# Attention scores, maxima and expert biases of a two layer decoder as products over all 128 rows

### Which function is being tuned?

```python
# layer 0, self attention: 16 heads of 32
q, k = apply_rope(q), apply_rope(k)
scores = einsum('bqhd,bkhd->bhqk', q, k) / sqrt(32) + causal
attn = softmax(scores);  out = einsum('bhqk,bkhd->bqhd', attn, v) @ wo
# layer 0, experts: 8, top 2
gate_up = einsum('th,ehj->etj', h, gate_up_proj) + gate_up_proj_bias[:, None, :]
expert_out = einsum('eti,eih->eth', act, down_proj) + down_proj_bias[:, None, :]
# layer 1, self attention: 16 query heads of 64, 4 key and value heads
sim = einsum('bihd,bjhd->bhij', q, k) + causal
```

### Which lines change?

The unused rows 96 to 127 of QS and KS are zeroed by ScalarE at the start, and the maxima and scores of the first self attention read all 128 rows. Rows 96 and 97 of QS, which hold the maxima of an earlier head pair, are zeroed by one more transfer with each stack from the fifth head pair on. The second product of the second self attention takes 128 rows: the low part of the keys is stacked twice, by four transfers in place of two. The one-hot and the biases of the experts take 128 rows, of which the one-hot's rows from 16 on are zero.

```diff
-        BIAS, BIAS_RAW = QS[0:16, 4:7, :], PB[0:16, 0:3, :]
+        BIAS, BIAS_RAW = QS[:, 4:7, :], PB[:, 0:3, :]
-        HOT = QS[0:16, 7, 0:2 * P].rearrange("p (b n) -> p b n", b=2)
+        HOT = QS[:, 7, 0:2 * P].rearrange("p (b n) -> p b n", b=2)
-        K1A, K1B, Q1S = QS[:, 0:4, :], QS[0:64, 4:8, :], KS[:, 0:4, :]
+        K1A, K1B, Q1S = QS[:, 0:4, :], QS[:, 4:8, :], KS[:, 0:4, :]
...
+            if x >= 4:
+
+                sp.dma_start(QS[96:98, s0:s0 + 2, :].rearrange("r j (h t) -> r (j h) t", h=2).bitcast(F32),
+                             idle_rows[0:2, :].bitcast(F32).unsqueeze(1).broadcast_to([2, 4, 256])).then_inc(
+                                 *mark(f"stack{x % 4}", x, 16))
...
+                if x == 0:
+                    pe.wait_ge(*when("key_rows", 1))
...
-                pe.matmul(ps[:, first:first + n], QS[0:96, slot(x, jj), i * P:n], KS[0:96, slot(x, jj), 0:n], start=True,
-                          stop=False)
+                pe.matmul(ps[:, first:first + n], QS[:, slot(x, jj), i * P:n], KS[:, slot(x, jj), 0:n], start=True, stop=False)
...
-                if x == 0:
-                    pe.wait_ge(*when("key_rows", 0))
...
-                pe.matmul(ps[:, cols], KS[0:98, slot(x, jj), k], QS[0:98, slot(x, jj), q], start=True, stop=False)
+                pe.matmul(ps[:, cols], KS[:, slot(x, jj), k], QS[:, slot(x, jj), q], start=True, stop=False)
...
-            v.scalar_tensor_tensor(out=BIAS, in0=BIAS_RAW, scalar=hot16[0:16, 0:1], in1=BIAS.bitcast(F32),
+            v.scalar_tensor_tensor(out=BIAS, in0=BIAS_RAW, scalar=hot16[:, 0:1], in1=BIAS.bitcast(F32),
...
-            act.activation(HOT[:, b % 2, :], ones[0:16, 0:1].broadcast_to([16, P]), ACT.Copy,
-                           scale=hot16[0:16, 1 + b:2 + b]).then_inc(*mark("hot", b))
+            act.activation(HOT[:, b % 2, :], ones[:, 0:1].broadcast_to([P, P]), ACT.Copy,
+                           scale=hot16[:, 1 + b:2 + b]).then_inc(*mark("hot", b))
...
-            pe.matmul(ps, Q1S[0:64, g, q], K1B[:, g, :], start=False, stop=False)
+            pe.matmul(ps, Q1S[:, g, q], K1B[:, g, :], start=False, stop=False)
...
-            pe.wait_ge(*when("k1_stack", 5))
+            pe.wait_ge(*when("k1_stack", 7))
...
-            for half in range(2):
-                sp.dma_start(K1B[32 * half:32 * half + 32, :, :].bitcast(F32), rows(half, 1)).then_inc(
-                    *mark("k1_stack", 4 + half, 16))
+            for n in range(4):
+                sp.dma_start(K1B[32 * n:32 * n + 32, :, :].bitcast(F32), rows(n % 2, 1)).then_inc(
+                    *mark("k1_stack", 4 + n, 16))
...
+            act.wait_ge(*when("idle_rows", 0))
+            for t in (QS, KS):
+                ins = act.activation(t[96:P, :, :], idle_rows[96:P, :].unsqueeze(1).broadcast_to([32, 8, 512]), ACT.Copy)
+            ins.then_inc(*mark("low_rows", 0))
...
+            sp.wait_ge(*when("low_rows", 0))
             for r in range(2):
                 sp.dma_start(KS[96 + r:97 + r, :, :].bitcast(F32), ones[0:64, :]).then_inc(*mark("key_rows", r, 16))
```

### What did one profiled run look like?

How to read it: one execution, slowest core, us unless ns; L and a number is a source line. 1 busy time by engine, 2 the same in 40 slices (tenths; PEclk the granted TensorE clock), 3 DMA queues, 4 the chain that set the end, 5 groups by cost and what they waited for, 6 DMA issues and landing times.

```text
span 790.3 us, 9213 instructions; the slowest of 8 cores (771.3 to 790.3 us)
## 1 busy us (share of the span) xinstructions
PE 680.5 (86%) x3151; PEld 480.2 (61%) x3151; DVE 527.2 (67%) x822; ACT 338.3 (43%) x531; POOL 197.5 (25%) x145
## 2 busy tenths in 40 slices
PE   7968899999999896979999999505859994979998
PEld 3855455488888665657777776404724472868676
DVE  6784145556457776569989998466736459785484
ACT  1022246731215142457777776410224403756382
POOL 5732023121252216000034430060071006151000
PEclk8988579999999898989999999855976997999999
DMA  6477359320130335899999998560582433740642
GB/s 192 122 228 190 101 147 291 114 80 27 55 110 25 132 85 188 261 307 336 345 312 327 331 323 277 179 183 0 132 220 102 98 62 107 178 142 2 218 179 70
DMA packets 53038, 133.89 MB, mean 169 GB/s; under 512 B 6992, under 2 KB 26960, under 8 KB 43392
## 3 DMA queue, kind: packets, MB, share of 16 engines
q1 hardware_dynamic: 46528, 103.15, 43.5%
q0 software_dynamic: 4304, 26.22, 10.0%
q10 hardware_dynamic: 2160, 3.93, 1.3%
HBM read 112.41 MB, written 19.66 MB: 167 GB/s over the span
## 4 chain that ended last, share of the span: by engine, by line
PE 61%; DVE 12%; issue 10%; DMA 8%; POOL 5%; ACT 2%; SPq 2%; POOLq 0%; DVEq 0%; ACTq 0%
PE PSUM L443 34%; PE PSUM L460 5%; PE PSUM L762 5%; DMA RAW<-weights_in 3%; PE PSUM L725 2%; PE PSUM L750 2%; PE PSUM L2079 2%; POOL f_rows_in L1386 2%; PE PSUM L1468 1%; PE PSUM L2306 1%; DMA f_rows_out<-PB 1%; POOL QS L1396 1%; DMA QS<-MR 1%; DVE WR L418 1%; DVE XT L470 1%
## 5 line engine op out<-in xcount | busy, mean ns | idle before, releaser
L443 PE MATMUL PSUM<-WR,XT 128*128 128x512 f32 (+1 forms) x744 | 180.2, 394 | 7.3 <-DVE XT L470 6.4
L443 PEld LDWEIGHTS PSUM<-WR,XT 128*128 128x128 f32 x744 | 135.9, 192 | 39.4 <-issue 12.5
L432 POOL TENSOR_TENSOR WR<-RAW,WR 128x2048 fp32r<-128x2048 f32 (+1 forms) x21 | 71.4, 3410 | 79.3 <-DVE WR L418 78.9
L443 PE MATMUL PSUM<-WR,SRC 128*128 128x512 f32 x336 | 84.6, 406 | 3.7 <-DVE XT L470 2.9
L460 PE MATMUL PSUM<-ident,PB 128*128 128x128 f32 x300 | 48.5, 298 | 41.0 <-DVE PB L517 28.8
L443 PEld LDWEIGHTS PSUM<-WR,SRC 128*128 128x128 f32 x336 | 63.8, 195 | 18.1 <-issue 5.2
L460 PEld LDWEIGHTS PSUM<-ident,PB 128*128 128x128 f32 x300 | 35.7, 150 | 53.4 <-DVE PB L517 30.2
L807 DVE TENSOR_REDUCE nmx<-PSUM 128x1 f32<-128x384 f32 (+3 forms) x48 | 28.2, 600 | 49.3 <-PE PSUM L727 49.1
L465 ACT ACTIVATE XT<-PSUM 128x512 fp32r<-128x512 f32 x49 | 27.8, 597 | 64.6 <-PE PSUM L460 64.1
L443 PE MATMUL PSUM<-XT,WR 128*128 128x512 f32 x168 | 42.0, 412 | 4.7 <-issue 4.7
L762 PE MATMUL PSUM<-PB,VB 128*64 128x512 f32 (+3 forms) x128 | 44.3, 516 | 0.0
(11 more groups left out here) (289 smaller groups left out, 1279.6 us busy)
## 6 DMA issues: line engine op xcount, KB each, us to landing
RAW<-weights_in SPq DMA_DIRECT2D x36, 1024.0 KB, 7.8
Q<-weights_in SPq DMA_DIRECT2D x6, 1024.0 KB
CT<-ctxT_in SPq DMA_DIRECT2D x17, 256.0 KB, 4.2
AO<-weights_in SPq DMA_DIRECT2D x4, 1024.0 KB, 8.1
ROW<-weights_in SPq DMA_DIRECT2D x4, 1024.0 KB
f_rows_in<-idle_rows SPq DMA_DIRECT2D x2, 1920.0 KB, 10.5
QS<-f_rows_in SPq DMA_DIRECT2D x15, 256.0 KB, 9.5
f_rows_out<-PB ACTq DMA_DIRECT2D x15, 256.0 KB, 7.7
```

What stands on the lines that cost most here:

```text
L432: eng.tensor_tensor(dst, raw_place(chunk)[1][:, :, cols], hi, ALU.subtract).then_inc(*split_mark(lo_sem(chunk), chunk, part))
L443: ins = pe.matmul(dst, lhs(l, kb), rhs(r, kb), start=first and kb == 0 and n == 0, stop=last and kb == blocks - 1 and n == 2)
```

### What were the times without the change?

| what | before |
|---|---|
| time, median of 3 | 788.03 us (787.64 to 790.34) |
| the profiled execution: its time, span of its slowest core | 792.08 us, 790.3 us |
| TensorE busy on core 1 | 680.5 us (86%) |
| VectorE, ScalarE, GpSimd busy on core 1 | 527.2, 338.3, 197.5 us |
| copy of 128 x 2048 numbers on ScalarE (L425), mean of one | 1910 ns |
| first instruction of ScalarE | at 9.48 us |

### What happened to the run time?

The kernel now needs 1.5% less time.

| what | before | after |
|---|---|---|
| time, median, timed side by side (4 runs each) | 789.18 us | 777.66 us (775.08 to 779.60) |
| after / before | 1 | 0.9853, 95% interval 0.9819 to 0.9886 |
| profiled execution, slowest core | 790.3 us (core 1) | 775.7 us (core 2) |
| profiled execution, mean of the 8 spans | 779.8 us | 769.9 us |

One of the four executions of the kernel before (824.51 us) was in a slower state of the chip: it counts in the median of 789.18 us (788.03 us without it), while this ratio and those of the experiments leave such executions out.

What follows compares the result with a forecast made beforehand. TensorE was taken as the bound, on the slowest core by its half clock; 5 us from the first attention plus 3 us from the second, 8 us less small costs, net about 7 us, gave 781 us, range 774 to 789.5.

Steps and rivals of the forecast that it cites:

- The clock of the first attention: First self attention, core 1: with 128 rows the granted clock leaves 0.50 sooner, lifting some 15 of 22 us, worth 5 us.
- The products' own durations should not change with rows: TensorE products given more rows: each product lasts as long as before, so no cost or gain was counted.
- The second attention: Second self attention, core 1: about 12 us at clock 0.50, of which a sooner rise was counted as 3 us.
- The added transfers are short and off the chain: Transfers added by the change, counted as 10: a small cost, since nothing on the chain waits for them.
- The zeroing on ScalarE: Kernel start: zeroing two 32 x 4096 blocks takes some 7.6 us, and the first normalised tile may come 1 us late.
- near 777 us: Whole kernel: cores that were warm already ended there, so the maximum over cores can't fall much further.

### Why was the prediction right on the time, and where its steps failed?

The prediction gave 781 us with a range of 774 to 789.5; the kernel took 777.66 us. The range held it, and the direction was right. Its parts fared unevenly.

What made the kernel faster is two things. In the experts, 45 products of 16 rows no longer leave their weight loads exposed: this stage is 5.0 us shorter in the mean of the cores, the largest part of the 9.9 us by which their mean span fell. In the first attention the cores that had been slowest leave the low clock sooner: 5.2 us from the slowest core before to the slowest after.

**The clock of the first attention: right, and one of two main causes.** It said that with 128 rows TensorE's granted clock would leave 0.50 (1.2 GHz) sooner, for 5 us on the slowest core. Before, cores 1, 2 and 4 stayed at 0.50 from 84 to 100 us while TensorE was busy 4.00 of every 4.00 us; after, every core was at 1.00 (2.4 GHz) from 92 to 96 us. (The prediction had core 1 without a gap from 80 us on; it waited for a transfer until 81.3 us.) Over all kernels measured, 11 of 24 cores with products of 96 and 98 rows were below full clock at 92 to 96 us, and 0 of 40 with 128 rows. Of the cores whose clock fell between 71 and 82 us, it stayed at 0.50 for 7 to 27 us with 96 and 98 rows (19 cores), and for 3 to 10 us with 128 rows (23 cores): not only do fewer cores fall, those that do come back sooner. With only these products put back to 96 and 98 rows and all else kept, the kernel took 784.72 us, ratio 0.9903 (0.9840 to 0.9967) where the full change has 0.9853 (0.9819 to 0.9886), and the stage grew by 4.6 us in the mean of the cores; the two intervals overlap, and the two were timed on different chips, so it is the clocks and not the time that show this cause. From the slowest core before to the slowest after the stage fell by 5.2 us, in the mean of all cores by 1.8; over all kernels it is 86.0 us with 96 and 98 rows and 81.7 us with 128. The size was partly luck. The prediction priced the low clock with a step of 384 columns at half clock (2.99 us) against one of 512 columns at full clock (1.94 us); like against like it is 2.99 against 1.65 us, by which 15 us at half clock would be worth 6.7 us and not 5. The added rows hold zeros almost throughout, so zeros do the work here. The Trainium skill (TensorE: Matmul & The Clock Gate, section What's actually happening) puts the clock down to how busy the engine has been. The traces agree in so far as the falls read here came during or right after waits for transfers (a wait until 81.3 us on core 1 before, until 121.6 us on core 2 after). The same section has a busy engine at the higher level; here products of 96 and 98 rows ran 20 us without a gap at 0.50 (84 to 104 us on core 1 before), so being busy did not by itself bring the clock back.

**"The products' own durations should not change with rows": wrong, and this is the failed step that mattered.** In the experts and the second attention a product of 16, 32 or 64 rows among products of 128 took 497 to 502 ns at full clock, the same product over 96 or 128 rows 391 to 397 ns, and from its start to the next start were 0.42 against 0.23 us. Its weight load does not run under the product before it but begins when the product does, and the next load is exposed too. The experts have 45 such products: their stage went from 175.8 to 170.8 us, and in a kernel with only these at 16 rows again it was 175.0 us on its six undisturbed cores. This 5.0 us, in every core whatever its clock, is the other main cause, and the prediction gave the experts nothing. The clock has no part in it: TensorE was at 0.50 for 10.7 us of this stage before and 11.9 us after, in the mean of the cores. With the expert and second attention parts alone, and nothing of the first attention's, the kernel took 784.99 us, ratio 0.9929 (0.9875 to 0.9983). It could have been read beforehand: on core 5 of the kernel before, the profile's groups by form had 497 ns for 16 rows and 502 for 64 beside 399 for 128.

**The second attention: 3 us expected from its clock, for the most part the wrong reason.** Its stage fell by 3.8 us, and with only its second product at 64 rows again it was back at 45.6 us. Most of this is the exposed load again, sixteen times: from the start of the second product to the next start were 0.43 against 0.24 us at full clock and 0.73 against 0.43 us at half clock, together 3.1 to 4.7 us. The clock did rise sooner as well: of this stage TensorE was at 0.50 for 17.6 us before and 12.7 us after in the mean of the cores, and for 17.6 to 18.9 us in the three kernels with 64 rows against 12.7 to 14.3 us in the five with 128. How much of the 3.8 us that gave was not separated; the loads alone leave little. (No core was at full clock throughout, not even core 6 before, which the prediction took for one: the clock was 0.50 for 13.8 us of its second attention.)

**"The added transfers are short and off the chain": wrong for two of them.** The stretch between experts and second attention grew from 74.9 to 78.2 us. With the second product of the second attention over 64 rows again, it was 77.4 us with four loads of the low keys and 75.0 us with two. They stand in SyncE's queue ahead of the query stack that the first score waits for. So of the 3.8 us gained 3.3 were given back, and with this whole part undone the kernel took 775.53 us in one execution on another chip, no more than with it (775.08 to 779.60). The prediction also counted 10 added transfers; the trace has 6, four of zero rows and two of keys.

**The zeroing on ScalarE, 1 us expected: not seen.** The two copies took 3.61 and 3.60 us, near the 7.6 us expected together, but the first copy behind them (L465) began at 9.71 us on core 5 and at 10.01 us on the same core before. The 1.28 us load of ScalarE's table, which stood right ahead of that copy before (from 8.71 us on), now stands ahead of the zeroing. Core 5 after:

```profile
1.27 1.28 ACT L2636 ACT_TABLE_LOAD   x1 [1.27 <-DVE idle_rows L2607]
2.56 3.61 ACT L2636 ACTIVATE QS<-idle_rows 32x4096 fp32r<-32x4096 bf16 x1
6.08 3.60 ACT L2636 ACTIVATE KS<-idle_rows 32x4096 fp32r<-32x4096 bf16 x1
9.71 1.09 ACT L465 ACTIVATE XT<-PSUM 128x512 fp32r<-128x512 f32 x2
```

The first score came 2.2 us earlier, not later, in the mean of the cores. In a kernel without zeroing it came 1.4 us earlier as well (64.6 us against 66.0), so single executions differ here by more than the 1 us in question, and what made the start earlier is not shown.

In sum, the 5.0 us of the experts and the 3.3 us given back to transfers were both missed, and the 2.2 us of the earlier start are not explained. The forecast time lay 3 us from the measured one for reasons of which about half were those given; that the missed gain and the missed cost partly cancelled was luck. So was the floor that the prediction saw "near 777 us" for warm cores: cores 5 and 6, at full clock through the first attention, had ended at 771.3 and 773.9 us.

### What carries over to other kernels?

Where products of 64 rows or fewer stand among products of 128, compare the rows by form: if those of few rows last longer and their loads show an idle wait before them, filling them up with zero rows can pay, without touching the sum. A long stretch in which TensorE is busy throughout and still at 0.50 (20 us here) is a sign that the mix of products, and not only a wait, keeps the clock down; look at all cores, since the metric takes the one that stayed there longest. Before adding transfers for such filling, look which later transfer in the same queue a wait hangs on.

### What did the runs show that had not been expected?

- 96 rows behave as 128 for the weight load (395 ns), 64 as 16 (498 and 497 ns), but the products of 96 and 98 rows in the first attention do not behave as those of 128 for the clock. So these are two different effects.
- In the first attention, where products of 64 columns stand between them, products of 96 rows and of 128 rows cost the same at full clock: 498 and 500 ns for 512 columns, and a step lasts 1.94 us before and 1.93 us after.
- Products over 128 rows do not prevent a fall. On core 2 after, a transfer of the maxima that took 8.40 us held a score until 121.6 us, the clock fell to 0.50, and it was back at 1.00 from 132 us. That and its fall at 76 us make it the slowest core in this stage, with 87.3 us. A fall between 121 and 126 us came on 5 of 40 cores with 128 rows in the first attention and on none of 24 with 96 and 98; what brings it there was not tried.
- In two executions a pair of neighbouring cores needed 16 to 20 us more in the experts than the others, at a granted clock of 0.81 with TensorE busy throughout. What lowered the clock stays open.
